# Freeing a load's buffer earlier in a patch-embedding stage, and joining row sums four tiles behind

**Profiler page.** One profiled execution on the slowest core, in us unless ns is written; L12 is line 12 of the kernel. 1 busy time (PEld: TensorE's weight loads), 2 busy tenths in 40 slices (PEclk: granted clock), 3 DMA queues, 4 the chain that ended last, 5 costly groups with the idle time before them and its releaser, 6 DMA issues. The chain is left out here.

```text
span 1965.2 us, 35921 instructions
## 1 busy us (share of the span) xinstructions
PE 1440.5 (73%) x10613; PEld 1084.0 (55%) x10613; DVE 1434.3 (73%) x3132; ACT 1247.0 (63%) x3008; POOL 449.0 (23%) x1032
## 2 busy tenths in 40 slices
PE   6888579888888728684444444428999959999967
PEld 6888467777777616462111111115555538888857
DVE  5777555566556648688999999978889857878840
ACT  2555433233333228597999999967999946777741
POOL 6111100000000000022333333334667610101100
PEclk9888789999999868896555555558999979999976
DMA  7666300000000013263111111112333362222200
GB/s 189 183 183 184 132 1 1 10 10 10 10 10 7 4 43 103 90 252 113 33 34 34 34 34 34 34 35 77 104 99 97 103 197 64 77 64 79 69 28 4
DMA packets 88257, 140.99 MB, mean 72 GB/s; under 512 B 12457, under 2 KB 69756, under 8 KB 88066
## 3 DMA queue, kind: packets, MB, share of 16 engines
q1 hardware_dynamic: 86049, 137.99, 24.0%
q0 software_dynamic: 1536, 1.90, 0.4%
q10 hardware_dynamic: 608, 0.31, 0.1%
HBM read 94.36 MB, written 45.80 MB: 71 GB/s over the span
## 5 line engine op out<-in xcount | busy, mean ns | idle before, releaser
L1346 PE MATMUL rw_ps<-rw_qk 32*128 32x273 bf16 x768 | 138.0, 404 | 231.5 <-DVE rw_sums L1381 139.0
L1415 ACT ACTIVATE rw_ps<-rw_ps,rw_nb 128x273 f32<-128x273 f32 x608 | 290.6, 524 | 15.4 <-POOL rw_nb L1313 14.1
L1374 DVE TENSOR_REDUCE rw_nm<-rw_ps 128x2 f32<-128x546 f32 x448 | 292.3, 696 | 10.8 <-PE rw_ps L1346 10.8
L1706 ACT ACTIVATE pr_e<-pr_ps 128x819 f32<-128x819 f32 x288 | 233.8, 854 | 33.5 <-PE pr_ps L1650 26.1
L1346 PEld LDWEIGHTS rw_ps<-rw_qk 32*128 32x128 bf16 x768 | 39.6, 99 | 329.9 <-DVE rw_sums L1381 154.1
L1782 DVE TENSOR_SCALAR pr_p<-pr_e 128x822 bf16<-128x822 f32 x288 | 175.6, 647 | 26.2 <-ACT pr_e L1706 14.2
L1415 ACT ACTIVATION_READ_ACCUMULATOR rw_ps<-rw_ps,rw_nb 128x1 f32 x608 | 164.1, 270 | 0.0
L1650 PE MATMUL pr_ps<-pr_q,raw_tiles 128*128 128x273 bf16 x864 | 151.6, 285 | 12.5 <-DMA pr_q<-kept_QK 12.1
L343 PE MATMUL im_psx<-im_weff,im_xt 120*128 120x193 f32 x784 | 145.1, 351 | 21.3 <-DMA im_xt<-in_xcol 20.6
L343 PEld LDWEIGHTS im_psx<-im_weff,im_xt 120*128 120x128 f32 x784 | 143.0, 207 | 22.1 <-DMA im_xt<-in_xcol 21.1
L1313 POOL TENSOR_TENSOR rw_nb<-rw_nm,c_sc 128x2 f32<-128x2 f32 x448 | 86.0, 194 | 268.4 <-DVE rw_nm L1374 268.4
(11 more groups left out here) (380 smaller groups left out, 3585.9 us busy)
## 6 DMA issues: line engine op xcount, KB each, us to landing
im_xt<-in_xcol SPq DMA_DIRECT2D x49, 480.0 KB, 10.7
kept_QK<-qk_qko SPq DMA_DIRECT2D x32, 411.0 KB, 2.8
rw_qk<-kept_QK SPq DMA_DIRECT2D x32, 411.0 KB
raw_tiles<-kept_QK SPq DMA_DIRECT2D x128, 51.4 KB, 1.8
pr_q<-kept_QK SPq DMA_DIRECT2D x32, 205.5 KB, 2.5
qz_yt<-kept_Y SPq DMA_DIRECT2D x32, 204.8 KB
out_hin<-kept_H SPq DMA_DIRECT2D x26, 252.0 KB, 3.2
out<-out_out SPq DMA_DIRECT2D x26, 252.0 KB, 3.0
```

The costliest lines, as they stand in the source:

```text
L1346: ins = pe.matmul(ps[:, bank + c, 0:N], qk[r, s, 0, g, t * 128:(t + 1) * 128], qk[r, s, 1, g, 0:N], start=True, stop=True)
L1374: v.tensor_reduce(nm[:, s, columns(pair)], ps[:, bank:bank + w, 0:N], AX.X, ALU.max, negate=True).then_inc(maxed, 1)
L1415: ins = act.activation(scores, scores, ACT.Exp, bias=nb[:, s, i:i + 1], scale=alpha, accum_out=zz[s][:, i:i + 1])
L1706: act.activation(e[:, w % 3, :, 0:N], ps[:, 3 * at:3 * at + 3, 0:N], ACT.Exp, scale=alpha).then_inc(exp_done[at], 1)
```

**Timings so far.**

- time, median of 3 runs: 1958.97 us (1951.82 to 1964.79)
- the profiled execution's own time: 1966.95 us
- its span: 1965.2 us
- products of the image stage, L343: 784 matmuls, 145.1 us, mean 351 ns
- idle of TensorE just before them: 21.3 us, of which 20.6 us ended by a load of `im_xt`
- loads of `im_xt`: 49 of 480 KB
- granted TensorE clock over the span: 0.822 of full speed

**Reference program.**

```python
xs = _shifted_concat(x)                  # the image and four copies shifted by one pixel
tokens = _patchify(xs, PATCH)            # 32 x 196 patches of 3840 values
normed = _layernorm(tokens, gamma, beta)
return jnp.einsum('bnd,de->bne', normed, W) + b
```

**Modification.** The next step's load of a tile waits for the last product of that tile (a new semaphore `multiplied`) and for its squares (`squared`), instead of for the evacuation of the bank. The products still wait for the evacuated bank. `LAG`, the distance at which the row sums join the products and the evacuations join the squares, goes from six tiles to four: TensorE now puts the sums of tiles 0, 1 and 2 behind the products of tiles 4, 5 and 6, and the sums of the other four behind all products; ScalarE's evacuations follow the same order.

```diff
-    LAG = TILES - 1
+    LAG = 4
...
+        multiplied = [m.sem(f"multiplied{s}") for s in range(TILES)]
...
-                        sp.wait_ge(taken[s], it)
+                        if it > 0:
+                            sp.wait_ge(multiplied[s], it)
+                            sp.wait_ge(squared, (it - 1) * TILES + (s + 1))
                         sp.dma_start(xt[:, s, :, :], T["xcol"][bass.ts(it * TILES + s, KP), :]
                                      ).then_inc(x_loaded[s], 16)
...
                         for k in range(KT):
-                            pe.matmul(psx[s][:, 0:D + 1], xt[:, s, k, :], weff[:, k, :], start=(k == 0), stop=(k == KT - 1))
+                            last = pe.matmul(psx[s][:, 0:D + 1], xt[:, s, k, :], weff[:, k, :], start=(k == 0), stop=(k == KT - 1))
+                        last.then_inc(multiplied[s], 1)
                         if s >= LAG:
                             mean_square(s - LAG)
```

**Estimate beforehand.** TensorE was taken to set the pace in the image stage; six steps losing 3.8 us each, 23 us, minus a little for the first step and the stage's end, gave 1937 us, range 1928 to 1949 us.

**Outcome.** The edit saved 1.2% of the run time.

| | before | after |
|---|---|---|
| time, median of 7 runs each | 1964.79 us (1951.82 to 1967.92) | 1940.83 us (1936.23 to 1941.84) |
| span of the profiled execution | 1965.2 us | 1936.8 us |
| image stage, from its first product to its last row sum | 175.9 us | 148.1 us |
| start of the text stage on TensorE | 231.73 us | 204.53 us |

The ratio of the times is 0.9881, with a 95% interval of 0.9855 to 0.9906. Of the 28.4 us between the two profiled executions, 27.2 us are already there when the text stage starts, so the gain lies in the image stage.

The account below looks back on a forecast made before the run.

Parts of the forecast that it names:

- the waits for loads vanish: Image stage: TensorE's wait for the first tile of the next step nearly vanishes, 6 transitions x 3.4 us = 20 us.
- the slow clock behind them goes with them: Image stage, products after the wait: the gap seems to cost about 2.6 us of slower clock, which may go too.
- the step shrinks until VectorE limits it: Image stage: TensorE would need only 20.3 us; VectorE, 20.0 us busy plus waits on GpSimd, is next; step 22 to 22.5 us.
- what the second half of the change is worth: Image stage, end of each step: earlier evacuation of three banks shortens the tail by some tenths of a us per step.
- the time to spare: Image stage, load queue: each load is issued with about 8 us to spare; Y's store can delay the first some 3 us.
- the step before and after: Image stage: a step falls from 26.3 us to 22 to 22.5 us, 6 x 3.8 = 23 us less.

**Why the prediction was right, and where it was not.**

The main cause: in the kernel before, TensorE stood still at the start of six steps for 3.4 us each (20.6 us in all) because the next tiles were loaded only once the PSUM banks were evacuated, which came behind all of the step's products, and behind each stand it ran at half clock for a while (20.25 to 21.75 us for the 112 matmul records of a step that otherwise took 18.65 us). The change lets the loads go out some 6 us before the next step's products. The image stage fell from 175.9 to 148.1 us, and the kernel from 1964.79 to 1940.83 us.

- **What was forecast.** 1937 us, between 1928 and 1949 us: the waits for loads vanish, the slow clock behind them goes with them, and the step shrinks until VectorE limits it. In kind all three came true; what each part of the change is worth and the sizes below did not.
- **Half of the gain is the clock, and this is shown.** With the late loads kept and the wait filled with ten idle products per step, the stage took 162.0 us, 13.9 us less, though nothing useful was added. The clock was 1.00 throughout against a mean of 0.90, although the loads still moved at 256 GB/s beside a step's first products, and the products took 130.6 us against 145.1 us: 14.5 us, or 2.4 us for each of six starts. The forecast read 2.6 us from the first step (18.7 us against 21.3 us) and was close. In the kernel before, stretches of 2 us at a step's start show 0.50, then one between 0.67 and 0.97, then 1.00. The Trainium skill, "TensorE: Matmul & The Clock Gate", Part 1, states two levels, 1.2 and 2.4 GHz, set by how busy the engine has been. The trace agrees with these two levels, if the value between them is read as a switch inside the stretch.
- **The other half is the waiting itself.** From 162.0 us, with the waits filled, to 148.1 us with the change another 13.9 us went: 20.6 us of waits for loads became 2.7 us, and 3.3 us of waits for VectorE's sums came in their place, which nets to 14.6 us.
- **Wrong: what the second half of the change is worth.** The forecast gave the release of the loads to their new wait alone and only some tenths of a microsecond per step to joining the sums four tiles behind. But with the old wait kept and only the four-tile distance changed the kernel took 1936.06 us (0.985 of before), and with the new wait alone 1943.06 us (0.986). In the image stage that is 149.75 and 149.3 us, against 148.1 us for both. The old wait was for the bank's evacuation, so evacuating the first three banks within the step frees the first loads as well. Either half is enough, and they don't add up: with either one VectorE already comes round every 21.5 us and sets the step.
- **Mis-sized: the time to spare.** The loads were to go out 8 us ahead. They went out 6.0 us ahead, behind the store of Y, and a tile still came 0.3 to 1.2 us late in four of the steps, 2.7 us in all.
- **Mis-sized: the step before and after.** The forecast shortened six steps from 26.3 to some 22.5 us, 23 us in all. But 26.3 us is one of the longest steps; from one start of products to the next the six took 25.5 us on average, and 21.1 us after the change. So they gave 26.5 us, and the last step 1.3 us more. That VectorE would be the next limit was right: in the middle steps it comes round every 21.48 us and waits for no other engine but GpSimd. The loads come close behind. With VectorE's running maximum of 1.7 us per step left out, its round shrank only to between 20.6 and 21.3 us, the waits moved from the sums to the loads, and the stage took 149.4 us in one run.
- **Why the total was so close.** In part by luck. The stage gave 27.8 us where 23 us were forecast, and the kernel before, 1958.97 us in the three runs known to the forecast, took 1964.79 us in seven: two misses of some 5 us each that nearly cancel in the time forecast. The medians of the kernel differ by 24.0 us, less than the stage gave; the runs of before spread over 16 us, and the stages behind the image stage differ by up to 10 us between the profiled runs of kernels with the same code there, for a reason that stays open. So the last few microseconds of the total are not the forecast's merit.

**What to carry to other kernels.**

Ask of each buffer which operation reads it last, and let the load wait for that one; where it waits for something later, finishing that later thing earlier can do the same, so try one of the two before building both. A short wait of TensorE can cost more than its length (here 3.4 us of waiting and 2.4 us of slower products): compare the same matmuls behind a wait and without one, and add the difference to what the wait's removal is worth. Then look which engine comes next, as its round caps what the removal brings. Filling the wait with matmuls that do nothing prices the clock by itself, and was a gain in its own right here (13.9 us of the stage), which may serve where a wait can't be removed.

**What was not expected of the hardware.**

The clock also fell where TensorE had hardly stood still. With the load's new wait alone, and all seven row sums behind a step's products, finer stretches show this (from and to in us, length, then busy us and instructions of TensorE, its weight loads, VectorE, ScalarE and GpSimd, then the granted clock, the DMA share and GB/s):

```profile
117.90:119.97 2.07, 1.64 (x16) 1.55 (x15) 1.97 (x6) 1.46 (x6) 0.00 (x0) 1.00 0.99 237
119.97:122.00 2.03, 2.03 (x11) 2.03 (x10) 1.73 (x5) 1.83 (x6) 0.00 (x0) 0.68 0.97 230
122.00:124.00 2.00, 2.00 (x8) 2.00 (x8) 1.98 (x7) 0.70 (x2) 1.58 (x1) 0.50 0.99 234
```

Before it lay the seven row sums, 14 matmul records of one column each, and 0.43 us of idle time, and the step's products took 20.30 us instead of 18.65. A step earlier the same row sums and 0.90 us of idle time cost nothing (the products took 2.87 and 16.03 us), and in the profiled execution of the whole change the clock was 1.00 in every step. So whether it fell differed between starts that look alike. Where it happened it cost 1.7 us: twice in this run (20.30 and 20.32 us), and twice with the four-tile distance alone, where the first 80 matmuls of a step took 15.05 and 15.07 us instead of 13.40. Why it fell at these starts and not at others is open.
